# Maxima matmuls placed between the score matmuls of a pair, and the mix placed in front of the block

### What is the reference?

```python
# per layer and head: q is 256x16, k and v are 4096x16
scores = q @ k.T * SCALE                # 256 x 4096
p = softmax(scores, axis=-1)            # exp(scores - row maximum) / row sum
attended = p @ v                        # 256 x 16
```

### What was edited?

`maxima` can now issue one of its two matmuls at a time (side 1 first, with the waits; side 0 last, with the signal). `score` takes such a half and issues it between its own two matmuls: the side 1 half inside the even score, the side 0 half inside the odd score. In `attend` the mix of the group before, and the shift in group 5, are issued ahead of both scores; before, they stood between them. The kinds, sizes and numbers of matmuls stay the same.

```diff
--- before.py
+++ after.py
@@ -1337,20 +1337,22 @@
                         last = mm(pair(7)[:, c, :], w_raw[0][:, t, c * P:(c + 1) * P], w_o2[:, t, :], t == 0, t == DC - 1)
                 last.then_inc(vo_ps, 1)
 
-            def maxima(layer, head, k):
+            def maxima(layer, head, k, sides=(1, 0)):
 
                 g0 = H * layer + head
                 t, c = k // (NMAX // TT), k % (NMAX // TT)
-                if k == 0:
-                    pe.wait_ge(k_in[head % NBUF], 64 * (g0 // NBUF + 1))
-                if NMAX * g0 + k >= 2:
-
-                    pe.wait_ge(max_part, NMAX * g0 + k - 1)
-                for side in range(2):
+                if 1 in sides:
+                    if k == 0:
+                        pe.wait_ge(k_in[head % NBUF], 64 * (g0 // NBUF + 1))
+                    if NMAX * g0 + k >= 2:
+
+                        pe.wait_ge(max_part, NMAX * g0 + k - 1)
+                for side in sides:
                     r = SIDE * side
                     last = mm(bank(max_banks(k) + side), qst[r:r + STACK, head, t * P:(t + 1) * P],
                               kst[r:r + STACK, head % NBUF, c * BANK:(c + 1) * BANK])
-                last.then_inc(max_ps, 1)
+                if 0 in sides:
+                    last.then_inc(max_ps, 1)
 
             def shift(layer, head):
 
@@ -1365,7 +1367,7 @@
                         last = mm(psum[r:r + 2, 7, t * P:(t + 1) * P], m12[:, head % 2, t, :], neg_ident[:])
                 last.then_inc(shift_ps, 1)
 
-            def score(layer, head, n):
+            def score(layer, head, n, between=None):
 
                 g0 = H * layer + head
                 if n == 0:
@@ -1379,6 +1381,9 @@
                     k = SK * (n // 2) + j
                     last = mm(psum[:, n % 2, j * T:(j + 1) * T],
                               kst[r:r + STACK, head % NBUF, k * P:(k + 1) * P], qst[r:r + STACK, head, :])
+                    if j == 0 and between is not None:
+
+                        maxima(layer, *between)
                 last.then_inc(scored, 1)
 
             def mix(layer, head, g):
@@ -1412,20 +1417,18 @@
 
                     d, k = divmod(AHEAD + g, NMAX)
                     d += 1
-                    for i in range(2):
+                    if g >= 1:
+                        mix(layer, head, g - 1)
+                    elif head >= 1:
+                        mix(layer, head - 1, GROUPS - 1)
+                    if g == 5 and left >= 1:
+                        shift(layer, head + 1)
+                    for i in (0, 1):
+                        between = (head + d, k, [1 - i]) if left >= d else None
                         if g < GROUPS - 1:
-                            score(layer, head, 2 * (g + 1) + i)
+                            score(layer, head, 2 * (g + 1) + i, between)
                         elif left >= 1:
-                            score(layer, head + 1, i)
-                        if i == 0:
-                            if g >= 1:
-                                mix(layer, head, g - 1)
-                            elif head >= 1:
-                                mix(layer, head - 1, GROUPS - 1)
-                            if g == 5 and left >= 1:
-                                shift(layer, head + 1)
-                        elif left >= d:
-                            maxima(layer, head + d, k)
+                            score(layer, head + 1, i, between)
                     if g == 2 and head >= 1:
                         total(H * layer + head - 1)
 
```

### Where does the old version spend its time?

One profiled execution on the slowest core, in us unless ns is written; L12 is line 12 of the kernel. 1 busy time (PEld: TensorE's weight loads), 2 busy tenths in 40 slices (PEclk: granted clock), 3 DMA queues, 4 the chain that ended last, 5 costly groups with the idle time before them and its releaser, 6 DMA issues.

```text
span 739.4 us, 14230 instructions
## 1 busy us (share of the span) xinstructions
PE 674.1 (91%) x5361; PEld 454.9 (62%) x5361; DVE 522.6 (71%) x812; ACT 425.1 (57%) x784; POOL 44.9 (6%) x67
## 2 busy tenths in 40 slices
PE   4999997899999999995967999999999949499997
PEld 4888875455555655543754555555555535299997
DVE  4556564779889898904448798989889245567774
ACT  3323224367878788771413687877878815246663
POOL 2000001000000000000000000000000060300000
PEclk9999998579999999996977899999999979789999
DMA  6466678213233236391000232313230020103440
GB/s 206 175 225 254 200 261 200 39 44 87 52 79 73 58 86 147 96 250 30 0 0 1 44 70 61 88 44 87 61 69 2 1 85 1 58 29 117 163 147 14
DMA packets 40016, 68.46 MB, mean 93 GB/s; under 512 B 12176, under 2 KB 23064, under 8 KB 36888
## 3 DMA queue, kind: packets, MB, share of 16 engines
q1 hardware_dynamic: 39960, 67.68, 33.1%
HBM read 50.50 MB, written 17.04 MB: 91 GB/s over the span
## 4 chain that ended last, share of the span: by engine, by line
PE 84%; DVE 9%; DMA 3%; ACT 2%; issue 1%; SPq 1%; DVEq 0%
PE psum L1234 82%; DVE mx L939 3%; DMA k_parts<-arena 1%; PE psum L1253 1%; DMA pbuf<-in_ctx 1%; DVE pbuf L1066 1%; PE psum L1285 1%; DMA kst<-k_parts 1%; DVE x L1023 0%; DVE rs L846 0%; DVE rs L837 0%; DVE stats L828 0%; ACT pbuf L646 0%; DVE rs L1121 0%; DVE w_rows L1176 0%
## 5 line engine op out<-in xcount | busy, mean ns | idle before, releaser
L939 DVE TENSOR_REDUCE mx<-psum 128x1 f32<-128x1024 f32 x256 | 308.9, 1222 | 51.8 <-PE psum L1234 47.2
L646 ACT ACTIVATE pbuf<-psum 128x512 f32<-128x512 f32 x512 | 284.6, 597 | 85.1 <-PE psum L1234 77.3
L1234 PE MATMUL psum<-qst,kst 50*128 50x256 f32 x1024 | 224.1, 327 | 1.6 <-ACT pbuf L646 1.4
L1234 PEld LDWEIGHTS psum<-qst,kst 50*128 50x128 f32 x1024 | 148.9, 192 | 112.2 <-ACT pbuf L646 89.8
L1234 PE MATMUL psum<-kst,qst 50*128 50x512 f32 x512 | 189.8, 478 | 8.2 <-DVE mx L939 6.7
L1234 PE MATMUL psum<-pbuf,vst 128*17 128x256 f32 x2048 | 164.8, 395 | 0.3
L1234 PEld LDWEIGHTS psum<-kst,qst 50*128 50x128 f32 x512 | 93.6, 195 | 17.1 <-DVE mx L939 12.2
L1234 PEld LDWEIGHTS psum<-pbuf,vst 128*17 128x17 f32 x2048 | 34.2, 96 | 36.4 <-issue 2.0
L548 POOL COPY vst<-values 128x512 f32<-128x512 f32 (+1 forms) x32 | 20.7, 648 | 544.7 <-PE psum L1234 440.3
L625 ACT ACTIVATE arena<-psum,zero_col 128x512 fp32r<-128x512 f32 x16 | 11.0, 690 | 46.0 <-PE psum L1234 46.0
L1234 PE MATMUL psum<-x_hi,expert_hi 128*128 128x256 f32 x144 | 30.5, 294 | 0.1
(11 more groups left out here) (193 smaller groups left out, 876.7 us busy)
## 6 DMA issues: line engine op xcount, KB each, us to landing
k_parts<-arena SPq DMA_DIRECT2D x16, 1024.0 KB, 4.6
kst<-k_parts SPq DMA_DIRECT2D x64, 256.0 KB, 4.5
kst<-k_parts SPq DMA_DIRECT2D x64, 128.0 KB, 4.5
pbuf<-in_ctx SPq DMA_DIRECT2D x8, 512.0 KB, 4.2
expert_raw<-in_L_ffn_gate_w SPq DMA_DIRECT2D x4, 512.0 KB, 3.8
expert_raw<-in_L_ffn_up_w SPq DMA_DIRECT2D x4, 512.0 KB, 4.6
expert_raw<-in_L_ffn_down_w SPq DMA_DIRECT2D x4, 512.0 KB, 5.9
pbuf<-in_L_ffn_gate_w SPq DMA_DIRECT2D x4, 512.0 KB, 3.7
```

Source lines behind the costliest of these rows:

```text
L646: nc.scalar.activation(pbuf[:, g % NBUF, n % 2 * BANK:(n % 2 + 1) * BANK], bank(n % 2), ACT.Exp, scale=SCALE).then_inc(probs, 1)
L939: nc.vector.tensor_reduce(mx[:, u % 2, k:k + 1], psum[:, b:b + 2, :].rearrange("p b n -> p (b n)"), AX.X, ALU.max).then_inc(max_part, 1)
L1234: return nc.tensor.matmul(o, lhsT, rhs, start=start, stop=stop, **k)
```

### How long did it take before?

| | before |
|---|---|
| time, median of three runs | 736.68 us (736.43 to 737.15) |
| profiled execution | 741.18 us, span 739.4 us |
| TensorE matmul busy | 674.1 us (91%) |
| VectorE busy | 522.6 us (71%) |
| ScalarE busy | 425.1 us (57%) |
| chain that ended last | 84% TensorE, 9% VectorE |
| 200 to 320 us, TensorE / VectorE / ScalarE busy | 119.88 / 103.92 / 97.12 of 120 us |
| 200 to 320 us, granted TensorE clock | 1.00 |

### What was expected?

TensorE was taken to set the pace at 1.26 us a group; the middle of 1.27 and 1.17 gave 1.22, saving 0.04 to 0.05 us in each of 256 groups, 11 us in all: 726 us, range 711 to 743.

### Did it help?

Change in run time: +5.5%.

The changed kernel takes 780.67 us (median of 4 runs, 774.85 to 783.85) against 736.91 us before: the ratio is 1.055, with an interval of 1.050 to 1.060. It is slower by about 44 us. The profiled execution of the changed kernel took 774.85 us, its lowest time, and that of before 741.18 us, above its median, so the two traces differ by 34 us only.

What follows compares the result with a forecast made beforehand.

Steps and rivals of the forecast that it cites:

- TensorE sets the pace and the others have slack: Regular attention group: TensorE takes 0.71 us for scores and maxima, 0.55 us for the mix; ScalarE waits 0.32 us.
- A regular group repeats in 1.26 us: Attention stretches, 256 groups: a group's period before the change, read from 202.41 to 203.67 us.
- The interleaving shrinks the 0.71 us of scores and maxima to about 0.5 us: Attention groups: one row tile's maxima matmul runs under the other's score matmuls, 0.71 us becoming about 0.5.
- The mix in front makes the odd score wait for its exponential, in a loop over two groups of 2.34 to 2.54 us: Attention loop of score-to-exponential, two exponentials, next odd score with maxima, and mix: 2.54 us without a shorter block, 2.34 with.
- ScalarE's additional copies sit inside the loop: Attention loop: ScalarE's copies lengthen it; together with two other effects 0.04 us more a group, 10 us, 747 us.
- the ways to a slower time: Attention groups: block not shrinking, maxima waiting for VectorE, ScalarE's copies in the loop; 747 us, chance of slower 0.28.
- The maxima's wait for VectorE holds back the second score matmul: Attention scores: maxima waiting for VectorE delay the second score matmul; part of the slower case's 0.04 us a group, 10 us.
- VectorE caps the gain: Attention heads: using all VectorE's idle time, 0.88 us a head, would save 28 us in 32 heads, giving 708 us.

### Why was the prediction wrong?

The forecast was 726 us, faster by 11 us, with a range of 711 to 743; measured were 780.67 us, slower by 44 us.

The main cause is the new place of the mix, in front of both scores of a group, while ScalarE's order stayed that of the old place. In each head TensorE now waits 0.64 us ahead of the first mix, for ScalarE's copy of the mixed values, and 0.51 us ahead of an odd score, whose bank is emptied late because ScalarE's copy of the shifts runs first. These 1.15 us account for the growth of a head in mid-attention from 11.72 to 12.90 us; in the whole run the idle time of TensorE ahead of scores and mixes grew by 34 us, as much as the two traces differ. With both copies moved by one exponential and nothing else, the changed kernel took 738.44 us (ratio to before 0.998, 0.994 to 1.002). The copy of the mixed values moved alone brought it to 754.59 us, the copy of the shifts alone to 767.25 us. So the forecast missed by two amounts: the two copies, 42 us, and the gain of the interleaving, 12 us, which did not come even without their waits (738.44 against 726).

The medians differ by 10 us more than the traces. The traced run of the changed kernel had the highest granted clock of its four (0.925 at 774.85 us, 0.910 at 783.85), and the times rise as the clock falls; what made it fall is not shown.

The place of the copy of the mixed values in the trace before, and the start of the first maxima matmul, both of which the steps below need:

```profile
202.41 0.50 PE L1234 MATMUL psum<-kst,qst 50*128 50x512 f32 x1
...
202.63 0.44 PE L1234 MATMUL psum<-qst,kst 50*128 50x256 f32 x2
...
203.92 0.38 ACT L663 COPY osb<-psum 128x256 f32<-128x256 f32 x1
...
204.52 0.63 PE L1234 MATMUL psum<-pbuf,vst 128*17 128x256 f32 x8
```

And in the changed kernel, from the last mix of a head to the copy:

```profile
215.41 0.63 PE L1234 MATMUL psum<-pbuf,vst 128*17 128x256 f32 x8
...
216.03 0.38 PE L1234 MATMUL psum<-qst,kst 50*128 50x256 f32 x1
...
216.65 0.60 ACT L646 ACTIVATE pbuf<-psum 128x512 f32<-128x512 f32 x1 [0.19 <-PE psum L1234]
...
217.15 0.37 ACT L663 COPY osb<-psum 128x256 f32<-128x256 f32 x1
```

Step by step:

- *TensorE sets the pace and the others have slack.* Right for the kernel before. But ScalarE's 0.32 us of idle time in a group is no slack for a matmul that waits for one given instruction of it: in the changed kernel ScalarE's idle time ahead of its exponentials grew (22.0 to 30.6 us between 200 and 320 us), and TensorE still waited 11.2 us for it there.
- *A regular group repeats in 1.26 us.* That is the shorter of two. The next group, from the mix at 203.12 to the one at 204.52, takes 1.40 us, so a pair takes 2.66 us.
- *The interleaving shrinks the 0.71 us of scores and maxima to about 0.5 us.* Wrong. In the changed kernel a block without a wait takes 0.67 us, and with both copies moved the regular ones take 0.82 (213.93 to 214.75). The row that said so stood in the trace before: the first maxima matmul already began at 202.41 us, together with the first odd score, so the two row tiles already ran side by side. The Trainium skill, "TensorEngine Tiling (Array Packing)", Key Properties, says that different tiles can load weights and multiply in parallel; the trace agrees (both records begin at 202.41 before and at 205.32 after), but then there was little left to gain. With the interleaving alone, the mix between the scores, the kernel took 747.2 us, slower than before by 1.2%.
- *The mix in front makes the odd score wait for its exponential, in a loop over two groups of 2.34 to 2.54 us.* The mechanism is there, its sum was too small. Where the loop sets the pace it takes 2.74 us: in the changed kernel an even score at 208.62 has its exponential at 209.24 (0.62, forecast 0.45 to 0.54), the pair of exponentials ends at 210.33 (1.09, as forecast), the odd score starts at 210.38 (0.05 later, which the forecast left out), the mix at 210.81 (0.43, forecast 0.25 to 0.36) and a mix takes 0.55 (as forecast). That is 1.37 us a group, above the 1.33 us of a pair's mean before, where 1.22 was forecast. The 0.62 us also stands in the kernel with the mix in front and no interleaving (205.75 to 206.37 us), so it isn't the maxima matmul between the two score matmuls that makes it.
- *ScalarE's additional copies sit inside the loop.* This was named among the ways to a slower time, and priced, together with two other things, at 0.04 us a group, 10 us in all. It is the cause, and it costs about four times as much (42 us by moving both copies). The 0.36 us copy of the shifts, ahead of the exponential that the next odd score waits for, becomes a wait of 0.51 us, and the wait of the first mix for the other copy was not in the forecast at all: it is the step that failed most. ScalarE copies the mixed values behind its third exponential of the next head. In the old order the score of that exponential was issued ahead of the last mix of the head, and the copy (203.92 to 204.30) was over before the next head's first mix at 204.52. In the new order the score comes behind that last mix (216.03, behind 215.41), its exponential at 216.65 and the copy at 217.15, so the first mix waits until 217.66.
- *The maxima's wait for VectorE holds back the second score matmul.* Not in the changed kernel: in a head of it (205.32 to 216.03) each maxima half ahead of a second even score matmul starts within 0.01 us of the first, the idle time ahead of the maxima is 8.6 us in the whole run, 8.2 before, and with the mix in front and no interleaving at all the kernel was slower still, 792.88 us. With the interleaving alone the wait shows, at some 0.1 us in a block whose maxima half began at 207.76 behind a reduction that ended at 207.71.
- *VectorE caps the gain.* Never reached. Its idle time grew with the head, since it waited for TensorE: 19.1 us ahead of its reductions between 200 and 320 us, 10.0 before.

The table puts the runs beside each other; a head's length is the distance of two successive copies of the values by GpSimd, in mid-attention.

| | time, us | a head, us |
|---|---|---|
| before | 736.91 | 11.7 |
| changed | 780.67 | 12.9 |
| interleaving alone | 747.20 | 12.0 |
| mix in front alone | 792.88 | 13.6 |
| changed, copy of mixed values earlier | 754.59 | 12.2 |
| changed, copy of shifts later | 767.25 | 12.6 |
| changed, both copies moved | 738.44 | 11.8 |
| before, both copies moved | 785.86 | 12.8 |

### What carries over to other kernels?

Work between two dependent steps of the busiest engine is cover for another engine's latency; before moving it, list what the other engine does in that time, the small copies too, and follow each to the instruction that waits for it. An order on one engine and the places of rare operations on its partner are one design: moved together they were even (738.44 us), either alone cost 6% (780.67 and 785.86 us). And before interleaving for overlap, look in the trace at the start times for overlap that is already there.

### What did the runs show of the hardware?

The first maxima matmul of the kernel before, in the other row tile, has its start at 202.41 us, 0.22 us ahead of the second odd score's matmul (202.63), which stands ahead of it in the program. The Trainium skill, "TensorE: Matmul & The Clock Gate", Part 3: Packing small matmuls — row/col tiling, says that matmuls start in program order; the records of this trace have the start times the other way round, and it is the records that the estimate of the gain should have used. The span of a block's six starts is 0.50 us in the old order (202.41 to 202.91) and 0.46 us in the new (205.32 to 205.78).

TensorE's granted clock was 1.00 through most of both attentions (from 200 to 320 and from 460 to 580 us in both traces), but in the changed kernel's trace it fell to 0.50, the lower of the two levels (1.2 GHz), from 610 to 629 us, in the last heads of the second attention. A mix took 1.06 us there (609.90) against 0.63 just before (608.72), and from the last copy of the values to the end of that attention the trace has 30.1 us, against 22.9 us in the kernel before, where the clock stayed at 1.00 to that end (594 us). In the 10 us before the fall TensorE was busy for 9.3 us; why the clock fell there is not shown.
